# A fused attention and mixture-of-experts kernel with the instruction order of every engine laid out anew

**Profiler page.** How to read it: one execution, slowest core, us unless ns; L and a number is a source line. 1 busy time by engine, 2 the same in 40 slices (tenths; PEclk the granted TensorE clock), 3 DMA queues, 4 the chain that set the end, 5 groups by cost and what they waited for, 6 DMA issues and landing times.

```text
span 236.0 us, 4996 instructions; the slowest of 8 cores (231.4 to 236.0 us)
## 1 busy us (share of the span) xinstructions
PE 224.5 (95%) x1647; PEld 179.3 (76%) x1647; DVE 189.5 (80%) x484; ACT 157.7 (67%) x384; POOL 146.1 (62%) x213
## 2 busy tenths in 40 slices
PE   8999888799999989999999999899999999999994
PEld 8989777556787777779767786578878887788783
DVE  0488599896785998876487886899999799899994
ACT  2003883799699778985997899855656763565551
POOL 4167224569897757642500425899968899989720
PEclk9888999999999999999999999999999999999999
DMA  6999999550867745000300003973000200102012
GB/s 177 269 300 320 378 355 297 190 176 14 297 229 282 254 153 207 3 1 4 91 0 1 3 0 40 252 148 104 0 0 4 89 0 0 47 0 89 1 44 89
DMA packets 7488, 28.95 MB, mean 123 GB/s; under 512 B 976, under 2 KB 1064, under 8 KB 5544
## 3 DMA queue, kind: packets, MB, share of 16 engines
q1 hardware_dynamic: 7464, 28.64, 37.7%
HBM read 26.51 MB, written 2.13 MB: 121 GB/s over the span
## 4 chain that ended last, share of the span: by engine, by line
PE 60%; DVE 14%; DMA 11%; ACT 6%; issue 5%; POOL 3%; DVEq 0%; ACTq 0%; POOLq 0%
DMA ring<-x_pos 8%; PE ps L757 5%; PE ps L736 4%; PE ps L760 4%; PE ps L758 4%; DVE bn L1148 4%; PE ps L852 4%; PE ps L739 4%; PE ps L737 4%; PE ps L796 3%; PE ps L790 3%; PE ps L791 3%; PE ps L965 3%; DMA w_buf<-route_rows 3%; PE ps L814 3%
## 5 line engine op out<-in xcount | busy, mean ns | idle before, releaser
L1148 DVE BATCH_NORM_STATS2 bn<-ring 128x6 f32<-128x256 f32 x128 | 43.4, 409 | 13.3 <-DMA ring<-x_pos 13.3
L710 POOL TENSOR_TENSOR h<-h,w_buf 128x512 f32<-128x512 f32 x36 | 48.3, 1370 | 7.3 <-ACT w_buf L1114 6.8
L1294 DVE SCALAR_TENSOR_TENSOR h_lo<-ps,h_hi 128x512 fp32r<-128x512 f32 x46 | 31.2, 683 | 10.3 <-ACT h_hi L1073 10.3
L1073 ACT ACTIVATE h_hi<-ps 128x512 fp32r<-128x512 f32 x46 | 27.4, 600 | 7.8 <-PE ps L760 4.5
L714 POOL TENSOR_TENSOR stored_lo<-h,stored_hi 128x512 fp32r<-128x512 f32 x18 | 26.6, 1476 | 8.1 <-ACT stored_hi L1090 7.9
L1095 ACT ACTIVATE h_hi<-ps 128x512 fp32r<-128x512 f32 x28 | 16.7, 599 | 21.3 <-DVE ps L1306 19.1
L703 POOL TENSOR_TENSOR h_lo<-h_raw,h_hi 128x512 fp32r<-128x512 f32 x18 | 23.1, 1291 | 10.6 <-ACT h_hi L1071 10.5
L757 PE MATMUL ps<-h_hi,w_hi 128*128 128x512 f32 x64 | 28.0, 438 | 0.2
L736 PE MATMUL ps<-xn_hi,w_hi 128*128 128x512 f32 x64 | 26.9, 420 | 1.3 <-DVE h_lo L1294 0.8
L1083 ACT ACTIVATE h<-ps,prm 128x512 f32<-128x512 f32 x36 | 24.3, 690 | 2.7 <-PE ps L760 2.6
L965 PE MATMUL ps<-zeros 128*128 128x128 f32 x172 | 25.0, 312 | 1.1 <-POOL zeros L648 1.1
(11 more groups left out here) (155 smaller groups left out, 481.9 us busy)
## 6 DMA issues: line engine op xcount, KB each, us to landing
ring<-x_pos SPq DMA_DIRECT2D x15, 1024.0 KB, 6.9
w_buf<-route_rows SPq DMA_DIRECT2D x12, 256.0 KB, 9.5
x<-x_chan SPq DMA_DIRECT2D x4, 512.0 KB, 10.8
x_own<-x_own_in SPq DMA_DIRECT2D x4, 512.0 KB, 11.5
out<-x SPq DMA_DIRECT2D x8, 256.0 KB, 2.0
ring<-x_pos SPq DMA_DIRECT2D x2, 512.0 KB, 14.1
w_T_sb<-w_T SPq DMA_DIRECT2D x2, 512.0 KB, 15.4
wqk_sb<-wqk_T SPq DMA_DIRECT2D x1, 512.0 KB, 17.1
```

The lines of the kernel that those rows point to most:

```text
L710: pool.tensor_tensor(h2[a][:], h2[a][:], w_buf[:, e, columns(j)], ALU.mult).then_inc(stored_weighed, 1)
L1073: act.activation(h1_hi[:, b % 2], z, ACT.Relu).then_inc(h1_hi_ready, 1)
L1148: op = dve.bn_stats(bn6[:, n % BN_SLOTS, h], chunk_view(k)[:, h].rearrange("p c j -> p (c j)"))
L1294: dve.scalar_tensor_tensor(h1_lo[:, b % 2], ps[:, bank1(b)], 0.0, h1_hi[:, b % 2].bitcast(F32), ALU.max, ALU.subtract).then_inc(h1_lo_read ...
```

**Starting point.**

| | us |
|---|---|
| median of 3 runs | 238.99 (237.51 to 239.67) |
| span of the profiled execution, slowest core (core 1) | 236.0 |
| spans of the eight cores | 231.4 to 236.0 |
| TensorE busy | 224.5 (95%) |
| VectorE busy | 189.5 (80%) |
| ScalarE busy | 157.7 (67%) |
| GpSimd busy | 146.1 (62%) |
| DMA, mean rate | 123 GB/s (share of the engines' time 1.00 from 12 to 36 us) |

**Computes.**

```python
def conv(x, Wq, bq, Wk, W1, W2):                 # B, C, T, F = 4, 128, 32, 256; 8 heads
    xp = jnp.transpose(x, (0, 1, 3, 2)); v = xp.reshape(B, C, F * T)
    xm = jnp.mean(xp, axis=3)
    q = xm @ Wq.T + bq; k = xm @ Wk.T
    ...
    w = softmax(einsum('bhcd,bhed->bhce', qh, kh))
    wv = einsum('bhce,bhed->bhcd', w, vh)
    ...
    s = sigmoid(relu(mean(y) @ W1.T) @ W2.T)
    return y * s[:, :, None, None]

def ffn(x, Wr, br, W1, ...):
    w = softmax(mean(x, axis=0) @ Wr + br)
    h = relu(bn1(einsum('bfd,edh->bfeh', x, W1) + b1))
    h = relu(bn2(einsum('bfeh,ehk->bfek', h, W2) + b2))
    y = einsum('bfeh,ehd->bfed', h, Wo) + bo
    return einsum('bfed,fe->bfd', y, w)

x = x + conv(ln_c(x), ...)
t = to_tokens(x)
x = from_tokens(t + ffn(ln_t(t), ...))
```

**Modification.**

```diff
--- before.py
+++ after.py
@@ -79,107 +79,108 @@
...
 PLAN = {
-    "busy": (0, 1, 2, 3, 4, 5, 6, 7, 8, 9, 10, 11, 12, 13, 14, 15, 16, 17, 18, 19, 20, 21, 22, 23, 24, 25, 26, 27,
-        28, 29, 30, 31, 32, 33, 34, 35, 36, 37, 38, 40, 41, 42, 43, 44, 45, 46, 47, 48, 49, 50, 51, 52, 53, 54, 55,
-        56, 57, 58, 59, 60, 66, 67, 68, 69, 71, 72, 77, 78, 79, 80, 81, 82, 83, 84, 85, 86, 87, 88, 96, 97, 98, 99,
-        103, 104, 105, 107),
-    "sum": (39, 62, 63, 64, 65, 101, 102, 120, 124, 133, 137, 141, 152, 163, 171, 172, 179),
-    "wr_mean": (61,),
-    "proj": (70, 127, 157, 187),
-    "key_rows": (74, 130, 173, 204),
-    "weights_T": (75, 76, 91, 93),
-    "scores": (73, 129, 161, 199),
-    "se1": (89, 138, 178, 209),
-    "se2": (90, 140, 180, 210),
-    "attn_T": (92, 145, 183, 213),
-    "values": (94, 95, 148, 149, 185, 186, 215, 218),
-    "x1_T": (100, 111, 153, 155, 188, 192, 219, 222),
-    "xn_T": (106, 115, 158, 159, 196, 198, 229, 231),
...
-    "logits": (116, 164, 200, 224),
...
-    "stats": (0, 1, 2, 3, 4, 5, 6, 7, 8, 9, 10, 11, 12, 13, 14, 15, 21, 22, 23, 26, 34, 35, 36, 37, 45, 46, 47, 48,
-        49, 50, 51, 52, 53, 54, 55, 56, 57, 58, 61, 62, 64, 65, 67, 70, 71, 73, 74, 75, 79, 81, 82, 83, 84, 85, 91,
-        92, 93, 94, 99, 100, 105, 106, 107, 108),
-    "wr_centre": (19,),
+    "busy": (0, 1, 2, 3, 4, 5, 6, 7, 8, 9, 10, 11, 12, 13, 14, 15, 16, 17, 18, 19, 20, 21, 22, 23, 24, 25, 26, 27, 28,
+        29, 30, 31, 32, 33, 34, 35, 36, 37, 38, 39, 40, 41, 42, 43, 44, 45, 46, 47, 48, 49, 51, 52, 53, 54, 55, 56,
+        57, 58, 59, 60, 62, 63, 64, 65, 66, 68, 69, 70, 74, 75, 76, 77, 78, 80, 81, 82, 83, 86, 87, 88, 92, 93, 94,
+        95, 96, 97, 98, 99, 101, 102, 104, 105, 106, 107, 109, 110, 116, 117, 118, 119, 120, 123),
+    "sum": (50, 61, 71, 72, 73, 115, 126, 134, 139, 149, 150, 157, 168, 177, 191, 193, 196),
+    "wr_mean": (67,),
+    "proj": (79, 144, 174, 205),
+    "scores": (84, 147, 183, 212),
+    "key_rows": (90, 148, 187, 220),
+    "weights_T": (85, 89, 91, 113),
+    "se1": (100, 154, 192, 225),
+    "se2": (103, 156, 194, 226),
+    "attn_T": (108, 158, 197, 228),
+    "values": (111, 112, 161, 162, 199, 200, 230, 231),
+    "x1_T": (114, 122, 165, 169, 204, 206, 236, 237),
+    "xn_T": (121, 130, 173, 178, 210, 214, 245, 246),
...
+    "logits": (133, 176, 213, 240),
...
+    "stats": (0, 1, 2, 3, 4, 5, 6, 7, 8, 9, 10, 11, 12, 13, 14, 15, 21, 22, 23, 27, 35, 36, 37, 39, 45, 46, 47, 48,
+        49, 50, 51, 52, 53, 54, 55, 56, 57, 59, 60, 61, 63, 65, 66, 68, 69, 72, 73, 78, 80, 81, 82, 83, 88, 89, 91,
+        92, 93, 95, 96, 98, 100, 101, 103, 109),
     "newton": (16, 17),
-    "centre": (18, 63, 89, 115),
...
-    "low_weights": (31, 32, 41, 43),
...
-    "x1": (38, 39, 87, 88, 117, 118, 138, 140),
-    "norm_t": (40, 42, 90, 120, 142),
-    "xn_low": (44, 60, 97, 98, 123, 124, 153, 154),
...
+    "centre": (19, 62, 90, 116),
+    "wr_centre": (18,),
...
+    "low_weights": (26, 31, 33, 42),
...
+    "x1": (38, 41, 84, 85, 117, 118, 138, 139),
+    "norm_t": (40, 44, 87, 120, 142),
+    "xn_low": (43, 58, 94, 102, 122, 126, 151, 154),
...
-    "add_experts": (202, 203, 221, 236, 237, 252, 263, 264),
...
+    "add_experts": (204, 205, 231, 233, 244, 262, 263, 264),
...
-    "pick": (0, 1, 2, None, None, 7, 8, 13, 16, 19, 21, 24, 28, 29, 32, 34, 36),
...
+    "pick": (0, 1, 2, None, None, 7, 9, 13, 16, 19, 21, 23, 26, 29, 33, 35, 36),
...
-    "xn_first": (9, 10, 30, 39, 42),
...
+    "xn_first": (8, 10, 30, 39, 42),
...
```

More of the change, by code:

```diff
@@ L88 @@
-    "proj": (70, 127, 157, 187),
-    "key_rows": (74, 130, 173, 204),
-    "weights_T": (75, 76, 91, 93),
-    "scores": (73, 129, 161, 199),
-    "se1": (89, 138, 178, 209),
-    "se2": (90, 140, 180, 210),
-    "attn_T": (92, 145, 183, 213),
-    "values": (94, 95, 148, 149, 185, 186, 215, 218),
-    "x1_T": (100, 111, 153, 155, 188, 192, 219, 222),
-    "xn_T": (106, 115, 158, 159, 196, 198, 229, 231),
[3 rows of a table removed]
-    "logits": (116, 164, 200, 224),
[3 rows of a table removed]
-    "logits_T": (122, 167, 202, 226),
-    "route_T": (232,),
@@ L116 @@
-    "wr_centre": (19,),
-    "newton": (16, 17),
-    "centre": (18, 63, 89, 115),
-    "k_copy": (20, 66, 95, 119),
-    "top": (24, 25, 68, 69, 101, 102, 125, 126),
-    "low_weights": (31, 32, 41, 43),
[L122 to L125, removed]
-    "x1": (38, 39, 87, 88, 117, 118, 138, 140),
-    "norm_t": (40, 42, 90, 120, 142),
-    "xn_low": (44, 60, 97, 98, 123, 124, 153, 154),
@@ new lines @@
+    "wr_mean": (67,),
[9 more added lines that the diff above has]
+    "xn_T": (121, 130, 173, 178, 210, 214, 245, 246),
[6 rows of a table added]
+    "logits": (133, 176, 213, 240),
+    "logits_T": (141, 184, 216, 242),
@@ new lines @@
+    "route_T": (248,),
+    "route_parts": (249, 251),
+    "spread": (255, 256, 259, 260),
+    "layer3_stored": (264, 265, 271, 276, 281, 291, 292, 295, 302, 303, 304, 310, 311, 315, 316, 317, 330, 332, 333,
+        334, 340, 341, 344, 345, 351, 352, 353, 356, 358, 363, 364, 365, 370, 374, 375, 376),
+    "layer3": (None,) * 36 + (270, 272, 277, 284, 285, 287, 288, 298, 301, 307, 312, 314, 323, 324, 326, 329, 331,
+        338, 346, 347, 357, 359, 361, 368, 369, 373, 377, 378),
+    "stats": (0, 1, 2, 3, 4, 5, 6, 7, 8, 9, 10, 11, 12, 13, 14, 15, 21, 22, 23, 27, 35, 36, 37, 39, 45, 46, 47, 48,
+        49, 50, 51, 52, 53, 54, 55, 56, 57, 59, 60, 61, 63, 65, 66, 68, 69, 72, 73, 78, 80, 81, 82, 83, 88, 89, 91,
+        92, 93, 95, 96, 98, 100, 101, 103, 109),
@@ new lines @@
+    "newton": (16, 17),
+    "centre": (19, 62, 90, 116),
+    "wr_centre": (18,),
+    "k_copy": (20, 67, 99, 121),
+    "top": (24, 25, 70, 71, 106, 107, 123, 124),
+    "gate_sum": (28, 29, 74, 75, 110, 111, 130, 131),
+    "se_in": (30, 76, 112, 132),
+    "se_relu": (32, 77, 113, 133),
+    "low_weights": (26, 31, 33, 42),
+    "gate": (34, 79, 114, 135),
+    "x1": (38, 41, 84, 85, 117, 118, 138, 139),
+    "norm_t": (40, 44, 87, 120, 142),
+    "xn_low": (43, 58, 94, 102, 122, 126, 151, 154),
@@ L134 @@
+    "logits_add": (64, 105, 127, 144),
[4 rows of a table added]
     "route_shift": (145,),
@@ L136 @@
     "route_low": (149, 150),
[L137 to L141, removed]
@@ L142 @@
-    "add_experts": (202, 203, 221, 236, 237, 252, 263, 264),
-    "column": (24,),
-    "root": (0, 1, 2, 4, 5, 16, 17, 29, 33, 38, 43, 50, 62, 64, 75, 83, 88),
-    "prm_root": (3,),
+    "low_bo": (153,),
+    "weigh": (None,) * 36 + (157, 159, 164, 166, 171, 173, 177, 179, 183, 187, 192, 193, 201, 202, 208, 212, 214, 218,
+        219, 226, 232, 237, 239, 247, 248, 252, 257, 258),
+    "stored_low_odd": (158, 165, 180, 185, 191, 196, 199, 206, 221, 222, 224, 230, 236, 242, 245, 246, 256, 260),
@@ L146 @@
+    "low2": (None,) * 36 + (161, 162, 168, 169, 174, 175, 181, 184, 186, 190, 195, 197, 203, 209, 210, 215, 216, 220,
+        227, 228, 234, 241, 243, 249, 253, 254, 259, 261),
+    "add_experts": (204, 205, 231, 233, 244, 262, 263, 264),
+    "root": (0, 1, 2, 3, 4, 17, 21, 29, 36, 41, 42, 50, 56, 62, 77, 78, 89),
+    "prm_root": (5,),
     "w1_sum": (6,),
+    "q_copy": (7, 47, 74, 102),
     "scale_weights": (8, 9),
-    "q_copy": (7, 45, 74, 99),
-    "high_weights": (12, 13, 18, 20),
-    "exp": (10, 11, 49, 53, 86, 90, 115, 118),
@@ L151 @@
[L151 to L156, removed]
[3 rows of a table removed]
-    "logits_copy": (36, 81, 113, 136),
-    "relu2": (31, 35, 39, 42, 44, 48, 52, 54, 57, 59, 65, 66, 70, 76, 80, 84, 89, 91, 94, 96, 100, 104, 111, 112,
-        117, 120, 121, 126, 127, 132, 137, 141, 149, 154, 155, 158),
-    "high_wo": (128,),
@@ L164 @@
[L164 to L172, removed]
@@ L173 @@
-    "pick": (0, 1, 2, None, None, 7, 8, 13, 16, 19, 21, 24, 28, 29, 32, 34, 36),
+    "exp": (11, 12, 51, 52, 87, 88, 112, 117),
+    "high_weights": (10, 13, 14, 18),
+    "se_exp": (15, 55, 92, 120),
+    "attn_T_copy": (16, 58, 95, 123),
+    "root_t": (19, 24, 66, 100, 133),
+    "x1_copy": (20, 25, 64, 73, 99, 105, 134, 135),
+    "xn_rest": (22, 28, 69, 103, 139),
+    "column": (124,),
+    "xn_copy": (23, 35, 70, 80, 106, 111, 143, 144),
[5 rows of a table added]
+    "logits_copy": (34, 82, 110, 138),
+    "high_wo": (128,),
@@ new lines @@
+    "route_exp": (141,),
+    "route_copy": (145,),
+    "route_high": (148, 149),
+    "high_bo": (127,),
+    "spread_copy": (153, 155, 161, 163),
+    "stored_high": (157, 159, 166, 167, 174, 175, 176, 181, 188, 189, 190, 194, 195, 197, 200, 201, 204, 206, 209,
+        216, 217, 218, 219, 223, 224, 227, 228, 232, 233, 234, 236, 237, 241, 245, 246, 247),
+    "high2": (None,) * 36 + (162, 164, 169, 170, 173, 177, 180, 182, 185, 187, 192, 193, 199, 203, 205, 211, 212, 214,
+        215, 222, 226, 231, 235, 238, 242, 243, 248, 249),
@@ L176 @@
     "scale_second": (5, 6),
-    "xn_first": (9, 10, 30, 39, 42),
-    "low1_pool": (11, 12, 14, 15, 17, 18, 20, 22, 23, 25, 26, 27, 31, 33, 35, 37, 38, 40),
```

(8 more changed lines are left out.)

**After the run.** Faster: a run takes 1.4% less time than it did.

The changed kernel took 235.59 us (median of 4 runs, 234.23 to 236.02) beside 239.10 us for the kernel before in the same session: 0.9856 of before, 95% interval 0.9817 to 0.9894, so 3.5 us faster.

The account below looks back on a forecast made before the run. The prediction took TensorE to bound the kernel. Net start of about +0.3 us, about 0 behind layer 1 and -1 us for the clock led to 238.0 us, range 234.5 to 241.5.

Parts of the forecast that it names:

- TensorE bounds it: Whole kernel: TensorE is busy for 224.5 of 236.0 us, almost without gaps from the first layer 1 at 46.02 us.
- The zeros delay the sums by 2.2 us: Ahead of the third sum: 68 zeros steps in place of 60, 16 more records, about +2.2 us on the path.
- The rival of 241.5 us: Zeros delay first sums 2.2 us on every core, delaying next loads; nothing recovered; slower by over 1% had chance 0.21.
- The earlier normalisation gives 1.9 us: Ahead of layer 1: the first normalisation no longer waits for the second half of x1 on VectorE, -1.9 us.
- Net start +0.3 us: Start of layer 1: added zeros and earlier normalisation together put it about 0.3 us later.
- The clock gives 1 us: Ahead of the first sum: more zeros cover a gap behind the slowest core's low clock; 1 to 2 us possible, -1 counted.
- Behind layer 1 about 0: After layer 1's start: idle time and switches -1 us, moved sum +1.1 us, moved transpose -0.5 us; sum about 0.

**Why the prediction came out on the right side, and where its sum was off.**

**Main cause.** The change made the kernel 3.5 us faster (0.9856 of before, interval 0.9817 to 0.9894), and the larger part of that comes from the new order behind the first layer 1, in which TensorE does the same work in 2.2 us less: fewer places where it changes from one kind of step to another, and fewer short waits. With the start of before and only the order behind layer 1 changed, the kernel took 0.989 of before, and the stretch from layer 1's start to the end took 185.5 us by the median of the cores instead of 187.7, while layer 1 started no earlier. With the new start and the old order behind it, it took 0.9963 of before (interval 0.9923 to 1.0003), so what the start is worth by itself is not clear of the noise. The two ratios multiply to 0.985, but their intervals are too wide to take that as a division of the whole. The prediction was 238.0 us, the right side at under a third of the size; the measured 235.6 us lay within its range.

**"TensorE bounds it."** Right. From layer 1's start on, busy time of TensorE is 98.0% of the stretch to layer 3 before and 98.6% after, and the 2.2 us were saved between its own matmuls, at changes of the kind of step and at short waits.

**The zeros delay the sums by 2.2 us.** About right: the last sum of the first batch element began at 21.2 and 21.7 us on the two cores of before with a clock of 0.997 or more, and at 22.4 to 23.8 us, by the median 23.4, after the change. (16 recorded zeros matmuls take 2.0 us at full clock; the 2.2 was read on a core at a granted clock of 0.81. The rival of 241.5 us is 0.3 more than 239.0 + 2.2.)

**The earlier normalisation gives 1.9 us.** Nearly right by the traces: from that sum to layer 1 it took 22.6 to 23.0 us on most cores before and 21.0 to 21.3 us on six cores after. No run shows this term by itself. With the changed order and the old zeros that stretch took 21.6 to 23.2 us, and with the old order and the new zeros 23.2, so the full gain needs the new order and the new zeros together. The kernel that moved the normalisation on VectorE, GpSimd and TensorE but not on ScalarE took 1.0173 of before, because ScalarE then stood 4.5 us waiting for the stats that had been moved behind. The order of an engine that was no bottleneck (67% busy) decided that.

**Net start +0.3 us.** Right at equal clock: 44.1 and 44.3 us on the two cores of before with a clock of 0.997 or more, a median of 44.5 us after.

**The clock gives 1 us.** The mechanism is there, but it isn't what made the kernel faster. Six of eight cores had a mean granted clock below 0.996 before, none after, and the median start of layer 1 fell from 45.8 to 44.5 us. On core 4 of before the granted clock was 0.50, the level of 1.2 GHz, from 38 to 41 us (0.83 in the mean from 36 to 46): its 16 matmuls of the values took 3.4 us instead of 2.05. Gaps of 0.24, 0.31 and 0.46 us stood ahead of them. The Trainium skill's page "TensorE: Matmul & The Clock Gate" (its Part 1, on the clock gate) says that activity releases the throttle and that idle time is what lets it fall; these rows agree on core 4, while on cores 0 to 3 and 5 of the same kernel gaps of the same length left the values at 2.05 us. The prediction had the slowest core's low clock come from a gap that more zeros would cover. That doesn't hold for this core: its 0.81 from 8 to 20 us came while TensorE was busy for 4.00 of 4 us from 8 to 12 and again from 16 to 20, so there was no such gap there; ahead of the first sum only core 3 had one, 2.25 us. And with the new order and the old zeros the kernel took 235.2 us, as fast as the changed one, with four cores below 0.996 again; and with the old order and the new zeros it took 1.0163 of before, where TensorE waited 0.6 to 3.5 us on every core for the operand of one step, with 8 of the zeros still to come behind it. Each added zeros step takes 0.24 to 0.28 us. In the changed order the sixteen brought the median start of layer 1 forward from 45.5 to 44.5 us, and the time stayed the same. Part of what the start gained was lost behind it: two cores of the changed kernel, at full clock, waited 1.5 to 1.6 us for the broadcast of the routing rows and needed 189.3 us behind layer 1's start, where their neighbours needed 185.5 to 186.5.

**"Behind layer 1 about 0."** This is the step that failed. The sum had -1 us for idle time and switches, +1.1 us for the sum that moves behind layer 1 and -0.5 us for the transpose that moves ahead. (These add to -0.4.) The moved work was sized about rightly; what the new order saves was put at 1 us and measured 2.2. Measured on core 0 of both kernels, the stretch from layer 1's start to the first layer 3 went from 103.0 to 101.1 us; one layer 1 step less (0.7 us) and the moved sum and transpose (+0.6 us) cancel nearly, so the order saved 1.8 us here, and a further 0.4 us behind layer 3's start. Idle time fell by only 0.6 us (2.0 to 1.4). The other 1.2 us is busy time, and it has two parts. One is the change from one kind of step to another: matmuls of the layers that come first behind another kind of step stand 0.47 to 0.50 us in flight instead of 0.39, and hold up the next by 0.1 us. The old order came back to the layers from other steps 39 times ahead of layer 3, the new one 35 times, and all of the difference lies in steps with smaller tiles than 128x128 (19 times and 14; from steps in full tiles 20 and 21). The mean in flight of each step's first matmul fell from 464 to 453 ns for layer 2 and from 431 to 424 ns for layer 1. The other part is short waits for other engines inside the runs of wide matmuls, 0.8 us less on core 0: they count as busy, since the matmul ahead is still in flight. On two cores that start layer 1 at the same time (45.6 us), both with the start of before, the new order saved 1.5 us of busy time in this stretch, about 1.1 at changes of kind and 0.5 at such waits. The Trainium skill's page "TensorEngine Tiling (Array Packing)" (section Key Properties) says that a change of the tiling mode drains TensorE; the rows agree: from start to start the last wide matmul ahead of a run of 128x32 tiles takes 0.33 us instead of 0.23, and the last matmul of that run 0.20 us to the next wide one, where a step in full tiles takes 0.03. The test from the other side: with four sums of the changed kernel pulled apart from the tiled steps beside them, nothing else moved, the stretch from layer 1's start to the end grew by 1.5 us, 1.2 us of it busy time ahead of layer 3; the changes of kind there cost 1.5 us more, and short waits 0.2 us less. (That is a single execution.) I had counted the transitions as "a few" and looked for idle time; the price lies in matmuls that the profile counts as busy.

**What stays open.** Behind a step in full tiles the first wide matmul still takes 0.31 us from start to start, not 0.23. That step differs from the layers in number format and in width, and no run changes one alone; the new order has one such return more than the old, so its gain does not lie there. Why there are fewer short waits in the new order wasn't traced engine by engine. The 0.4 us gained behind layer 3's start wasn't tested, nor what brings the late broadcast of the routing rows on some cores. The old rest behind the new start took 2.0 us longer than behind its own, 0.6 us of it moved work, so start and rest suit each other; but which of its steps has to move wasn't tried.

**What to carry to other kernels.**

Where TensorE is at 95% or more, don't read what is left to gain from idle time alone: compare the start-to-start times of like matmuls, find those that are longer at a change of the kind of step or at a short wait, and lay small tiled steps side by side. Zeros matmuls that fill idle stretches belong where the data is late: in a fixed order each one ahead of ready data costs its full time (0.24 to 0.28 us here), and zeros behind a wait for late data add to it, where ahead of it they would have filled it. Here the time was the same with and without sixteen of them. When a step is moved forward on one engine, move whatever stands ahead of its partners on all the others too, those that are seldom busy included.

**What the runs showed of the hardware that I had not expected.**

- A pulled-apart sum cost 0.3 us of TensorE's busy time beside 1.05 us of its own work (four of them 1.2 us), more than the 0.20 us read from the two starts beside it: the hand-over from the sum's last matmul to the next wide one takes another 0.20 us instead of 0.03.
- Sixteen added zeros steps with the rest of the order kept made the kernel 1.6% slower, though each takes only 0.24 to 0.28 us: layer 1 began 2.2 us later by the median, and at 51.0 us on a core that had waited 3.46 us for a load, with 8 of the zeros still to come behind it.
- A core can be at a lower clock without a gap: on two cores of the kernel before the granted clock was 0.81 from 8 to 20 us while TensorE was busy throughout, mostly with zeros matmuls; two others of the same die had 1.00 at least to 12 us.
- Gaps of less than 1 us each were enough ahead of a stretch at low clock: after 0.24, 0.97 and 0.37 us of idle time the values' matmuls took 3.58 us instead of 2.05. In the kernel before the same matmuls took 2.05 us on cores 0 to 3 and 5 behind gaps of 0.24, 0.31 and 0.46 us, so gaps of this size make it possible and not certain.
